# Two tiles' grams at a time, each split into two 64-row matmuls in two PSUM banks

**Trace summary.** How to read it: one execution, slowest core, us unless ns; L and a number is a source line. 1 busy time by engine, 2 the same in 40 slices (tenths; PEclk the granted TensorE clock), 3 DMA queues, 4 the chain that set the end, 5 groups by cost and what they waited for, 6 DMA issues and landing times.

```text
span 690.5 us, 10305 instructions
## 1 busy us (share of the span) xinstructions
PE 662.9 (96%) x2645; PEld 489.1 (71%) x2645; DVE 529.8 (77%) x1376; ACT 444.3 (64%) x1537; POOL 466.5 (68%) x406
## 2 busy tenths in 40 slices
PE   0899999999999999999999999999999999999998
PEld 0566777777777767676677776777777776767776
DVE  2469898888898989898755567888889898989910
ACT  1266867777677868585743555777767786858801
POOL 5778787878787868787653465686878685535600
PEclk9999999999999999999999999999999999999999
DMA  7222236432312232222213002223131212210000
GB/s 235 49 74 64 85 82 220 122 90 49 91 44 58 58 73 67 52 75 60 81 49 90 2 17 51 74 51 90 49 91 44 69 47 63 73 34 2 0 1 0
DMA packets 54762, 45.20 MB, mean 65 GB/s; under 512 B 35129, under 2 KB 37809, under 8 KB 54449
## 3 DMA queue, kind: packets, MB, share of 16 engines
q1 hardware_dynamic: 48659, 39.75, 20.8%
q0 software_dynamic: 5632, 1.33, 2.2%
q10 hardware_dynamic: 414, 3.48, 1.5%
HBM read 9.31 MB, written 0.00 MB: 13 GB/s over the span
## 4 chain that ended last, share of the span: by engine, by line
PE 94%; DMA 2%; DVE 2%; ACT 1%; issue 0%; ACTq 0%; DVEq 0%
PE ps_y L322 22%; PE ps_y L323 22%; PE ps_y L324 21%; PE ps_x L305 13%; PE ps_tail L333 5%; PE ps_z L353 5%; DMA gram<-k 2%; PE ps_tail L346 1%; ACT k_hi L668 1%; PE ps_y L405 1%; DVE prod L517 1%; PE ps_y L467 1%; PE ps_z L391 1%; DVE k_lo L532 0%; PE ps_y L364 0%
## 5 line engine op out<-in xcount | busy, mean ns | idle before, releaser
L487 DVE SCALAR_TENSOR_TENSOR sums<-ps_y,x_g,sums 128x128 f32<-128x128 f32 x1152 | 319.9, 346 | 106.0 <-PE ps_y L324 96.8
L754 POOL TENSOR_TENSOR sums<-sums,scaled 128x512 f32<-128x512 f32 x224 | 289.7, 1293 | 141.5 <-ACT scaled L590 128.4
L590 ACT ACTIVATE scaled<-ps_y,x_g 128x128 f32<-128x128 f32 x896 | 254.0, 387 | 105.4 <-PE ps_y L324 105.4
L322 PE MATMUL ps_y<-k_hi,x_hi 128*128 128x512 f32 x640 | 315.2, 492 | 1.4 <-DVE x_lo L522 1.4
L323 PE MATMUL ps_y<-k_lo,x_hi 128*128 128x512 f32 x640 | 253.6, 396 | 0.0
L324 PE MATMUL ps_y<-k_hi,x_lo 128*128 128x512 f32 x640 | 252.1, 394 | 0.0
L723 POOL DMA_INDIRECT rows_in<-table,idx x176 | 175.9, 1000 | 43.7 <-issue 35.6
L590 ACT ACTIVATE sums<-ps_y,x_g 128x128 f32<-128x128 f32 x512 | 146.6, 372 | 78.1 <-PE ps_y L324 76.9
L322 PEld LDWEIGHTS ps_y<-k_hi,x_hi 128*128 128x128 f32 x640 | 120.2, 188 | 53.4 <-issue 20.5
L323 PEld LDWEIGHTS ps_y<-k_lo,x_hi 128*128 128x128 f32 x640 | 120.6, 188 | 48.4 <-issue 22.9
L324 PEld LDWEIGHTS ps_y<-k_hi,x_lo 128*128 128x128 f32 x640 | 120.5, 188 | 29.5
(11 more groups left out here) (69 smaller groups left out, 163.9 us busy)
## 6 DMA issues: line engine op xcount, KB each, us to landing
second<-x_t SPq DMA_DIRECT2D x108, 240.0 KB, 3.3
first<-x_t SPq DMA_DIRECT2D x45, 80.0 KB
rows_in<-table,idx POOLq DMA_INDIRECT x176, 2.4
gram<-k ACTq DMA_DIRECT2D x1, 2560.0 KB, 14.1
k_sb<-k SPq DMA_DIRECT2D x1, 2560.0 KB, 10.2
x_t<-x_t SPq DMA_DIRECT2D x28, 80.0 KB
blocks<-x_g SPq DMA_DIRECT2D x128, 10.0 KB
x_t<-rows_in SPq DMA_DIRECT2D x28, 27.5 KB
```

The lines of the kernel that those rows point to most:

```text
L322: pe.matmul(y[:], hi, k1_hi[:, ks], start=True, stop=False)
L487: dve.scalar_tensor_tensor(out=acc, in0=y, scalar=s, in1=acc, op0=ALU.mult, op1=ALU.add).then_inc(mac_done, 1)
L590: ins = act.activation(dst[:, i * H:(i + 1) * H], ps_y[q % YR][:, i * H:(i + 1) * H], ACT.Copy, scale=x0_g[:, g % GR * DG + j, n * MB + i: ...
L754: pool.tensor_tensor(dst, dst, scaled[:, add % SR, :], ALU.add).then_inc(pool_added, 1)
```

**Old kernel.**

- time, median of 3 runs: 690.41 us (689.55 to 690.54)
- the profiled execution, its own time: 692.44 us
- its span in the profile: 690.5 us
- granted TensorE clock, mean: 0.998
- TensorE matmul busy: 662.9 us (96%)
- TensorE weight load busy: 489.1 us (71%)
- VectorE busy: 529.8 us (77%)
- ScalarE busy: 444.3 us (64%)
- GpSimd busy: 466.5 us (68%)

**Computes.**

```python
e = stack([tbl_f[ids[:, f]] for f in range(40)], axis=1)      # (512, 40, 16), f32
x = e
for k in (k0, k1, k2):                                        # (128,40,40), (128,128,40), (128,128,40)
    x = einsum('bhd,bmd,ohm->bod', x, e, k)                   # (512, 128, 16)
    outputs.append(sum(x, axis=-1))                           # (512, 128)
h = concatenate([*outputs, dense_ctx], axis=1)                # (512, 400)
h = maximum(h @ W_top1 + b_top1, 0)                           # 512
h = maximum(h @ W_top2 + b_top2, 0)                           # 256
y = h @ W_top3                                                # (512, 1)
```

**Change tried.** Grams are made for two tiles at a time. Each tile's gram becomes two matmuls that contract 64 partitions each (four samples), with 164 columns of the block diagonal: the lower half writes `ps_tail`, the upper half `ps_x1` (the last pair uses `ps_h2[0]` in its place). The buffer `blocks` and the mask hold four samples' columns in place of eight. ScalarE empties each bank of a pair with one activation of 328 columns, so their number is as before. The pair matmuls wait until the grams of the bank have been copied, and a pair of grams waits for the z0 sum that reads `ps_x1`. The places of the grams in a group move.

```diff
@@ -58,12 +58,12 @@
 REDUCE_Q = 6
 
 TURN = HALF
-X0B_Q = [12 if g == TURN + 1 else 8 for g in range(G)]
-GRAM = [((3, DG * g - 2), (13, DG * g - 1), (23, DG * g), (34, DG * g + 1)) for g in range(G)]
-GRAM[0] = ((23, 0), (34, 1))
-GRAM[TURN] = ((3, HT - 2), (10, HT - 1))
-GRAM[TURN + 1] = ((1, HT), (4, HT + 1), (7, HT + 2), (16, HT + 3), (23, HT + 4), (34, HT + 5))
-LAYER3_Q, LAYER3_STEPS = 13, 27
+X0B_Q = [8 for g in range(G)]
+GRAM = [((2, 2 * g - 2), (12, 2 * g - 1)) for g in range(G)]
+GRAM[0] = ()
+GRAM[TURN] = ((2, HT // 2 - 2), (10, HT // 2 - 1))
+GRAM[G - 1] = (*GRAM[G - 1], (33, NT // 2 - 2))
+LAYER3_Q, LAYER3_STEPS = 15, 25
 IN_SBUF = (0, TURN + 1, TURN + 2)
 IN_PSUM = tuple(L for L in range(G) if L not in IN_SBUF)
 MLP1_Q, MLP2_Q, MLP3_Q = ((3, 6), (13, 16)), (22, 24), 30
@@ -73,7 +73,8 @@
 ND = 16
 O1, O2 = F1 // P, F2 // P
 GM = M + 1
-GW = KB * GM
+RB = KB // 2
+GW = RB * GM
 
 F32 = mybir.dt.float32
 F32R = mybir.dt.float32r
@@ -102,7 +103,7 @@
         b1_sb = sb("b1_sb", [P, O1])
         b2_sb = sb("b2_sb", [P, O2])
         ident = sb("ident", [P, P])
-        mask = sb("mask", [P, KB])
+        mask = sb("mask", [P, RB])
         dense_sb = sb("dense_sb", [ND, B])
 
         ids_sb = sb("ids_sb", [ROWS, G * TG], I32)
@@ -193,6 +194,9 @@
         ps_h1 = (ps_x1, *ps_y[0:O1 - 1])
         ps_h2 = (ps_y[YR - 2], ps_y[YR - 1])
 
+        def gram_banks(p):
+            return ps_tail, ps_h2[0] if p == NT // 2 - 1 else ps_x1
+
         block = ctx.enter_context(nc.Block())
 
         @block.sync
@@ -242,7 +246,7 @@
                 k0 = g % GR * DG
                 for i in range(KB):
                     own = slice(i * D, (i + 1) * D)
-                    sp.dma_start(blocks[own, g % 2, :, i * GM:i * GM + M],
+                    sp.dma_start(blocks[own, g % 2, :, i % RB * GM:i % RB * GM + M],
                                  x0_g[own, k0:k0 + DG, :]).then_inc(blocks_in[g % 2], 16)
 
             def store_y(h):
@@ -301,6 +305,8 @@
                 if t == 0 and L:
                     pe.wait_ge(x1l_ready, L)
                     pe.wait_ge(z0_ready, L)
+                    if L > 1:
+                        pe.wait_ge(gram_ready, (L - 1) * DG)
                 pe.wait_ge(prod_ready, L * NPAIR + t + 1)
                 pe.matmul(ps_x1[:], pairs[:, t * H:(t + 1) * H], prod[:, t % PR, :],
                           start=(t == 0), stop=(t == NPAIR - 1)).then_inc(pair_mm, 1)
@@ -323,15 +329,22 @@
                 pe.matmul(y[:], hi, k1_lo[:, ks], start=False, stop=False)
                 pe.matmul(y[:], lo, k1_hi[:, ks], start=False, stop=True).then_inc(full, 1)
 
-            def gram_block(n, x0_groups):
-                g, k = n // DG, n % DG
-                pe.wait_ge(x2_ready, n + 1)
+            def gram_pair(p, x0_groups):
+                g = 2 * p // DG
+                pe.wait_ge(x2_ready, 2 * p + 2)
                 pe.wait_ge(blocks_in[g % 2], 16 * KB * (g // 2 + 1))
                 pe.wait_ge(x0g_ready, x0_groups)
-                if n:
-                    pe.wait_ge(gram_ready, n)
-                pe.matmul(ps_tail[:, 0:GW], x2_k[:, n % X2R, :], blocks[:, g % 2, k, :],
-                          start=True, stop=True).then_inc(gram_full, 1)
+                pe.wait_ge(z0_ready, min(g + 2, G))
+                if p:
+                    pe.wait_ge(gram_ready, 2 * p)
+                for n in (2 * p, 2 * p + 1):
+                    own = slice(n % 2 * GW, (n % 2 + 1) * GW)
+                    for r, dst in enumerate(gram_banks(p)):
+                        rows = slice(r * P // 2, (r + 1) * P // 2)
+                        ins = pe.matmul(dst[:, own], x2_k[rows, n % X2R, :], blocks[rows, g % 2, n % DG, :],
+                                        start=True, stop=True)
+                        if n % 2:
+                            ins.then_inc(gram_full, 1)
 
             def x0_blocks(g, grams):
                 if g < 2:
@@ -428,8 +441,8 @@
                         x0_groups = g + 2
                     for at, n in GRAM[g]:
                         if at == q:
-                            gram_block(n, x0_groups)
-                            grams = n + 1
+                            gram_pair(n, x0_groups)
+                            grams = 2 * n + 2
                     if g == TURN and 0 <= q - LAYER3_Q < LAYER3_STEPS:
                         if q == LAYER3_Q:
                             pe.wait_ge(late_in, 16 * 8)
@@ -443,15 +456,16 @@
                             mlp2(0, MLP2_Q.index(q))
                         if q == MLP3_Q:
                             mlp3(0, O2)
-            gram_block(NT - 2, G)
             for o in range(O1):
-                if o == 1:
+                if o == 0:
+                    pe.wait_ge(gram_ready, NT - 2)
+                elif o == 1:
                     pe.wait_ge(mac_done, G * NV * MB)
                     pe.wait_ge(scaled_ready, G * NS)
                 mlp1_dense(1, o, ps_h1[o][:, 0:HB])
             for o in range(O1):
                 mlp1_z0(1, o, ps_h1[o][:, 0:HB])
-            gram_block(NT - 1, G)
+            gram_pair(NT // 2 - 1, G)
             pe.wait_ge(y_ready, 1)
             layer3(1, 0, M)
             for o in range(O1):
@@ -492,7 +506,7 @@
                 dve.wait_ge(mac_done, (g * NV + V_AT[j + 1]) * MB)
                 dve.wait_ge(pool_added, g * NADD + ADD_AT[j + 1])
                 if n >= X2R:
-                    dve.wait_ge(gram_full, n - X2R + 1)
+                    dve.wait_ge(gram_full, (n - X2R) // 2 * 2 + 2)
                 dve.tensor_reduce(x2_k[:, n % X2R, :], sums[:, n % NJ].rearrange("p s o -> p o s"),
                                   AX.X, ALU.add).then_inc(x2_ready, 1)
 
@@ -537,7 +551,7 @@
             dve.wait_ge(blocks_zeroed, 1)
             dve.wait_ge(small_in, 16 * 2)
             dve.tensor_copy(blocks[:].rearrange("p a j (b m) -> p (a j) b m", m=GM)[:, :, :, M],
-                            mask[:].unsqueeze(1).to_broadcast([P, 2 * DG, KB])).then_inc(blocks_init, 1)
+                            mask[:].unsqueeze(1).to_broadcast([P, 2 * DG, RB])).then_inc(blocks_init, 1)
             dve.wait_ge(k1h_ready, 1)
             dve.wait_ge(gathered[0], 16 * TG)
             for c in range(CHUNKS - NPAIR):
@@ -621,16 +635,18 @@
                     act.wait_ge(ys_full, (L - XR + 1) * NS)
                 act.activation(x1_hi[:, L % XR, :], ps_x1[:], ACT.Copy).then_inc(x1h_ready, 1)
 
-            def gram_out(n):
-                act.wait_ge(gram_full, n + 1)
-                if n >= HT:
-                    act.wait_ge(z2_full, n // HT)
-                    act.wait_ge(z1_ready, n // HT)
-                elif n == 0:
+            def gram_out(p):
+                act.wait_ge(gram_full, 2 * p + 2)
+                if p >= HT // 2:
+                    act.wait_ge(z2_full, 2 * p // HT)
+                    act.wait_ge(z1_ready, 2 * p // HT)
+                elif p == 0:
                     act.wait_ge(k1l_ready, CHUNKS)
-                k = n % HT
-                act.activation(gram[:, :, k * KB:(k + 1) * KB], ps_tail[:, 0:GW].rearrange("h (b m) -> h m b", m=GM),
-                               ACT.Copy).then_inc(gram_ready, 1)
+                k = 2 * p % HT
+                tiles = gram[:, :, k * KB:(k + 2) * KB].rearrange("h m (t r b) -> h r m t b", t=2, b=RB)
+                for r, src in enumerate(gram_banks(p)):
+                    act.activation(tiles[:, r], src[:, 0:2 * GW].rearrange("h (t b m) -> h m t b", t=2, m=GM),
+                                   ACT.Copy).then_inc(gram_ready, 1)
 
             def z1_out(h):
                 act.wait_ge(gram_ready, (h + 1) * HT)
@@ -701,8 +717,7 @@
                             relu2(0, o, ps_z[:, o * HB:(o + 1) * HB], O2 - 1)
                     if g == TURN + 1 and q == Y_Q:
                         y_out(0)
-            gram_out(NT - 2)
-            gram_out(NT - 1)
+            gram_out(NT // 2 - 1)
             z1_out(1)
             z2_out(1)
             for o in range(0, O1, 2):
@@ -801,7 +816,7 @@
         "w3": np.ascontiguousarray(a["W_top3"].reshape(O2, P).T),
         "ident_in": np.eye(P, dtype=np.float32),
         "select_in": select.reshape(ROWS, SELW),
-        "mask_in": np.repeat(np.eye(KB, dtype=np.float32), D, axis=0),
+        "mask_in": np.tile(np.repeat(np.eye(KB // 2, dtype=np.float32), D, axis=0), (2, 1)),
     }
     nc = bacc.Bacc("TRN2", target_bir_lowering=False, num_devices=1)
 
```

**Estimate beforehand.** TensorE, with 94% of the chain, was taken to bound the kernel. Pair savings summed to 17.5, 13 or 7 us; taking 11.5, with added copies about paid back, gave 679 us, between 672 and 689.

**Effect.** New time over old: 1.0047, so close to no change.

The change made the kernel slower: 692.94 us (692.48 to 694.97, five runs) against 690.41 us (689.55 to 690.63), a ratio of 1.0047 with a 95% interval of 1.0029 to 1.0066. The profiled execution after took 694.97 us, with a span of 693.0 us; the one before took 692.44 us, with a span of 690.5. The two profiles thus differ by 2.5 us, as the medians do.

What follows compares the result with a forecast made beforehand.

Steps and rivals of the forecast that it cites:

- TensorE bounds the stream, and a gram of 328 columns costs it 0.55 us: Stream of matmul starts: TensorE carries 94% of the chain; a two-pass gram costs 0.55 us, 64 of them 35 us.
- The condition that VectorE keeps up: Whole run: a shorter gram shortens it nearly one for one if VectorE (77% busy) and ScalarE (64%) keep up.
- The two halves run side by side, four to five pass times for a pair: Pair's matmuls on TensorE: at least four passes of 0.137 us, 0.55 us, or nearer five, 0.69 us, against 1.10.
- Weight loads may hold it back, 0.87 us for a pair: Pair's weight loads on TensorE: eight passes whose loads follow one another, 0.109 us each as in the transposes, need 0.87 us.
- A saving of about 0.36 us per pair, 11.5 us in all: Over 32 pairs: savings of 0.55, 0.41 or 0.23 us each give 17.5, 13 or 7 us; 11.5 taken as middle.
- Waits for x1's bank are short: Pair's write to x1's bank: waits should be short, since it is idle between groups; no size given.
- Two copies together add 0.5 us ahead of layer 3 in each half, and the gram that leaves the final stretch pays for them there: Ahead of layer 3: two 0.47 us ScalarE copies together add about 0.5 us; the gram leaving the end repays about that.
- The strongest other side was no overlap, at 699 us: Pair's passes: no overlap, 0.17 us each, 1.37 us a pair instead of 1.10, time 699 us; slower overall had chance 0.14.
- The slowest case worked out: Pair's passes: loads following one another need 0.87 us, saving 0.23 us per pair, 7 us over 32 pairs.

**Why the prediction was wrong.**

The main cause: work in row tiles (matmuls that use 64 of the 128 rows, two side by side) did go at double speed, but each visit to them cost TensorE 0.40 us that full-width matmuls don't pay. A pair of grams so held the stream of banks up for 0.95 us, against 2 x 0.55 = 1.10 us before, and two waits took the rest: 13 of the pairs waited 0.26 us more for a copy out of the bank they write, and in 14 groups the bank ahead of a pair waited 0.15 us for VectorE. The stream of banks gained 0.8 us (615.48 us before, 614.71 us after), and the end of the run lost 3.8 us in the two profiles.

By these numbers the account is, as an estimate: 31 pairs of 0.55 us in place of 1.10 save 17.1 us; the visits take 12.4 of them, the waits for the copy 3.4, the waits for VectorE 2.1 and the end 3.8, which makes the kernel 4.6 us slower. Of the 2.1 us between that and the 2.5 us measured, 0.5 was gained at the start, and 0.95 by a wait ahead of layer 3 of the first half that is gone. The rest was not traced.

- *TensorE bounds the stream, and a gram of 328 columns costs it 0.55 us.* Right for what TensorE itself does. The condition that VectorE keeps up failed in places: TensorE waited 0.15 us for it ahead of 14 of the pairs, though it is busy 77% of the span, and 1.10 us at the end. With the eight passes of each pair issued twice, the kernel took 710.42 us, 17.5 us more than the changed one, for 32 x 0.55 us of more passes.
- *The two halves run side by side, four to five pass times for a pair.* Right, and at the good end: both halves start at 186.69 us and go on at 0.14 us a pass. The Trainium skill, TensorE: Matmul & The Clock Gate, "The mechanism", tells of the same overlap for tiles in different row groups; the trace agrees, with starts 0.00 to 0.01 us apart.
- *Weight loads may hold it back, 0.87 us for a pair.* Wrong as a mechanism. In the doubled pairs, eight further loads passed in 0.56 us. The 0.87 came from the busy time of the 40-row transposes divided by their passes; in the stream of starts four of those passes cost 0.55 us, which already holds a way in and out of row tiles. The total of a pair came near 0.87 for that other reason.
- *A saving of about 0.36 us per pair, 11.5 us in all.* This is the step that failed. The sum had no term for going from the full array to row tiles and back. It is 0.40 us: the first load of the pair and the first load behind it aren't fetched ahead, and four steps of the stream are about 0.1 us too long. It is paid once for a visit: with the passes issued twice a pair held the stream up for 0.56 us more, not for 0.95. What is left is 1.10 - 0.95 = 0.15 us for each pair. With the same pairs made of full-width matmuls the kernel took 702.3 us, 9.4 us more than in row tiles (7.6 of them in the stream of banks): row tiles do pay against full-width pairs, most of which cost 1.18 us behind bank 2, but hardly against the single grams of before.
- *Waits for x1's bank are short.* Right for that bank: a step of the stream with a matmul of layer 1 in it took 1.56 us before and after. The wait was on the other one: the gram behind bank 12 may write the tail bank only when ScalarE has copied the embeddings out of it, at 195.25 us, when the stream was ready at 195.11. With those pairs two banks later, each cost 0.96 us, the stream of banks took 3.5 us less, and the kernel took 689.71 us, 3.2 us less.
- *Two copies together add 0.5 us ahead of layer 3 in each half, and the gram that leaves the final stretch pays for them there.* Wrong. In the first half nothing was added: a wait of 0.95 us for a copy even went, as layer 3 now starts two banks later. At the end TensorE waited 1.00 us for the copies in place of 0.62. And the gram that left had filled the time in which TensorE waits for VectorE's last sums, so TensorE idled there for 1.10 us. It then ran at the half clock for longer: in the profiled run the granted clock was 0.81 over ten microseconds of layer 3, where it was 1.00 before, and layer 3 took 19.14 us in place of 17.50. In the old kernel, moving this one gram alone gave 693.67 us, 3.5 us slower. With the old order put back in the changed kernel, all addresses kept, it took 690.97 us: 689.35 to 689.96 in its runs at full clock, more in the others. How long the half clock lasts isn't settled by the order: with the second pair of each group two banks later and the end as in the changed kernel, layer 3 took 17.50 us and the end 37.0 us; with the old order put back, TensorE still idled 0.56 us in the profiled run and layer 3 took 19.4 us. VectorE's part in that is seen but was not tested: its last sums end 2.07 us after the third matmul of the last bank starts, and 1.56 us in the old kernel.
- *The strongest other side was no overlap, at 699 us.* It didn't happen. The time ended on the slow side by the cost of the visits, the two waits in the stream and the end together, none of which had a term in the sum.

The range of 672 to 689 us missed at its upper end for the same reason. The slowest case worked out, eight passes at 0.87 us with nothing ahead or behind them, saves 7 us and gives 683 us; the 6 us from there to 689 stood for no named cost, and the visits alone cost twice as much.

**What to carry to other kernels.**

Count a visit to row tiles as its passes plus a fixed cost for the way in and out (0.40 us here), and put enough work in one visit: eight passes of 164 columns win only 0.15 us. The sign of that cost can stand in the trace already, as here in the transposes of 40 rows: in the kernel before, the first of them starts 0.32 us after the matmul ahead of it (118.67 and 118.99 us) where a steady stream has 0.23. The whole step across that bank is 1.25 us (118.67 to 119.92), so four passes of only 40 columns hold the stream up for 0.55 us, as long as a full-width gram of two passes of 328. Before work is gathered in fewer places of a stream, see whether the engine that empties the banks keeps up at each of them. And before work is taken out of the last stretch, see what wait it was filling and what the granted clock does there.

**What the runs showed that was not expected.**

- The addresses of buffers moved the stream of banks by 4.3 us, as far as two profiles show it. With two more buffers between the others it took 610.32 us, and 614.62 us with the same two behind all others; the mean step from the second to the third matmul of a bank was 0.229 and 0.232 us. That step isn't the whole of it, as it is 0.235 us in the kernel before, whose plain banks take 0.70 us too; over 465 plain banks the two runs differ by 4.0 us (324.0 and 328.0). Medians: 686.72 and 690.97 us. Which buffer does it was not tried.
- Two f32 matmuls of 328 columns in a row mostly cost 0.08 us more than two that stand apart (0.63 us from start to start). In a few pairs of the same kernel they cost nothing more (0.55 us), so it isn't the standing together alone.
- TensorE's weight load ahead of 14 pairs waited for VectorE, at banks where it didn't in the kernel before. Why VectorE is late there was not tested. It is busy 77% of the span in both kernels, so the page's share doesn't tell it.
- The run-to-run spread of every variant that idles TensorE at the end goes with the granted clock: in the kernel before with one gram moved, 690.83 us at a mean clock of 1.0 and 697.94 us at 0.99.
